# Routing of a two-half mixture of experts: earlier places, weights by tanh, single-expert first landings

### What is the reference?

```python
logits = jnp.einsum('bsd,de->bse', x, gate_w) + gate_b
probs = jax.nn.softmax(logits, axis=-1)
top_probs, top_idx = jax.lax.top_k(probs, 2)
top_probs = top_probs / jnp.sum(top_probs, axis=-1, keepdims=True)
dispatch = jnp.sum(jax.nn.one_hot(top_idx, n_experts, dtype=x.dtype) * top_probs[..., None], axis=-2)
h1 = jnp.einsum('bsd,edh->bseh', x, w1)
h2 = jnp.einsum('bsd,edh->bseh', x, w2)
hidden = jax.nn.silu(h1) * h2
expert_out = jnp.einsum('bseh,eho->bseo', hidden, w3)
return jnp.einsum('bseo,bse->bso', expert_out, dispatch)
```

### Which lines change?

The softmax over the two chosen logits was exp(gap), plus 1, reciprocal and a product; it is now tanh(gap / 2), from which both weights come by one multiply-add each. Tanh is in the table set of silu, so the set is loaded once ahead of the experts. The second choice, the weights and the transposition of half 0 stand further up in run 3; of half 1, the logits, the second choice and the weights stand further up among the experts, and the low half of the tokens further down. The first landing of a half carries one expert, with a semaphore of its own, the next one carries one too, and the further landings are issued after the first has arrived.

```diff
--- before.py
+++ after.py
@@ -51,7 +51,7 @@
     {"skip": 0, "dtp": 1, "b": 2, "c": 2},
     {"skip": 1, "out": 0, "variance": 0, "xi": 1, "dtp": 2, "b": 3, "c": 3},
     {"skip": 1, "out": 0, "variance": 0, "xi": 1, "dtp": 2, "b": 3, "c": 3},
-    {"skip": 1, "out": 0, "centre": 1, "variance": 1, "gate": 2, "turn": 6},
+    {"skip": 1, "out": 0, "centre": 1, "variance": 1, "gate": 2, "turn": 4},
 ]
 ACT_AT = [
     {"silu": 2, "softplus": 3, "parts": 5},
@@ -63,7 +63,7 @@
     {},
     {"gated": 0, "scale": 1},
     {"gated": 0, "scale": 1},
-    {"gated": 0, "add": 1, "scale": 2, "logits": 3, "second": 4, "tokens": 4, "weights": 5, "parts": 5},
+    {"gated": 0, "add": 1, "scale": 2, "logits": 3, "second": 4, "weights": 4, "tokens": 5},
 ]
 POOL_AT = [
     {"dt": 2, "rest": 3, "low": 4},
@@ -73,9 +73,9 @@
 ]
 
 PE_LAST = {"states": 0, "out": 1, "centre": 2, "variance": 3, "gate": 5, "turn": 9}
-ACT_LAST = {"square": 2, "root": 3, "tokens": 5, "ratio": 7, "dispatch": 9}
+ACT_LAST = {"square": 2, "root": 3, "tokens": 6, "ratio": 7, "dispatch": 9}
 LAG = 3
-DVE_LAST = {"gated": 0, "add": 1, "scale": 4, "logits": 6, "second": 7, "tokens": 7, "weights": 9, "parts": 9}
+DVE_LAST = {"gated": 0, "add": 1, "scale": 4, "logits": 4, "second": 5, "weights": 7, "tokens": 9}
 
 TQ = T // 4
 
@@ -1107,9 +1107,9 @@
             act.activation(t.tokens[j][0:64, q * T:(q + 1) * T], x[64 * q:64 * q + 64, j * T:(j + 1) * T], ACT.Copy)\
                .then_inc(S("tokens"), 1)
 
-    def ratio_exp(j):
+    def ratio_tanh(j):
         act.wait_ge(S("gap"), j + 1)
-        act.activation(t.gap, t.gap, ACT.Exp).then_inc(S("ratio"), 1)
+        act.activation(t.gap, t.gap, ACT.Tanh, scale=0.5).then_inc(S("ratio"), 1)
 
     def dispatch_out(j):
         act.wait_ge(S("turned"), j + 1)
@@ -1160,10 +1160,10 @@
                 split(r + 1)
         if r == 0:
             gelu()
+    act.preload_act_table_set("silu_and_others")
+    ratio_tanh(0)
     tokens_high(0)
-    ratio_exp(0)
     dispatch_out(0)
-    act.preload_act_table_set("silu_and_others")
     for e in range(EXPERTS):
         silu_hidden(e)
         if e == ACT_LAST["square"]:
@@ -1175,9 +1175,7 @@
         if e == ACT_LAST["tokens"]:
             tokens_high(1)
         if e == ACT_LAST["ratio"]:
-            act.preload_act_table_set("natural_log_exp_and_others")
-            ratio_exp(1)
-            act.preload_act_table_set("silu_and_others")
+            ratio_tanh(1)
         if e == ACT_LAST["dispatch"]:
             dispatch_out(1)
     for e in range(EXPERTS):
@@ -1207,7 +1205,10 @@
 
     def weigh_act(n):
         pair = n // 2
-        pool.wait_ge(S(f"d_in{pair % 4}"), 16 * (pair // 4 + 1))
+        if n % EXPERTS == 0:
+            pool.wait_ge(S("d_first"), 16 * (n // EXPERTS + 1))
+        else:
+            pool.wait_ge(S(f"d_in{pair % 4}"), 16 * (pair // 4 + 1))
         pool.wait_ge(S("h1_act"), n + 1)
         part = t.act_h[n % ACTS]
         pool.tensor_tensor(part, part, wide(t.landing, n, 1), ALU.mult).then_inc(S("act_d"), 1)
@@ -1353,11 +1354,9 @@
 
         _, _, sent, _, weight, ratio = t.route_tiles(j)
         dve.wait_ge(S("ratio"), j + 1)
-        mark(dve.tensor_scalar(weight, t.gap, 1.0, None, ALU.add))
+        mark(dve.tensor_scalar(weight, t.gap, -0.5, 0.5, ALU.mult, ALU.add))
+        mark(dve.tensor_scalar(ratio, t.gap, 0.5, 0.5, ALU.mult, ALU.add))
         after()
-        mark(dve.reciprocal(weight, weight))
-        after()
-        mark(dve.tensor_tensor(ratio, t.gap, weight, ALU.mult))
         mark(dve.tensor_tensor(rows(sent), rows(t.first), spread(weight), ALU.mult))
         after()
         mark(dve.tensor_tensor(rows(t.second), rows(t.second), spread(ratio), ALU.mult))
@@ -1394,6 +1393,8 @@
             at = DVE_AT[r]
             for k in range(PAIRS):
                 inject(r, k)
+                if k == at.get("second"):
+                    pick_second(0)
                 for piece, w in PIECES:
                     if piece // 2 == k:
                         scan(r, piece, w)
@@ -1406,14 +1407,11 @@
                 if k == at.get("logits"):
                     logits(0)
                     pick_first(0)
-                if k == at.get("second"):
-                    pick_second(0)
+                if k == at.get("weights"):
+                    weigh(0)
+                    sum_dispatch(0)
                 if k == at.get("tokens"):
                     tokens_low(0)
-                if k == at.get("weights"):
-                    weigh(0)
-                if k == at.get("parts"):
-                    sum_dispatch(0)
         for e in range(EXPERTS):
             if e == DVE_LAST["gated"]:
                 gated(3)
@@ -1426,12 +1424,11 @@
                 pick_first(1)
             if e == DVE_LAST["second"]:
                 pick_second(1)
+            if e == DVE_LAST["weights"]:
+                weigh(1)
+                sum_dispatch(1)
             if e == DVE_LAST["tokens"]:
                 tokens_low(1)
-            if e == DVE_LAST["weights"]:
-                weigh(1)
-            if e == DVE_LAST["parts"]:
-                sum_dispatch(1)
             gate_hidden(e)
         for e in range(EXPERTS):
             gate_hidden(EXPERTS + e)
@@ -1492,6 +1489,12 @@
             sp.wait_ge(S("decay"), SP * 4)
         if pair >= 4:
             sp.wait_ge(S("act_d"), 2 * (pair - 4) + 2)
+        if i == 0:
+            for e, landed in ((0, "d_first"), (1, f"d_in{pair % 4}")):
+                sp.dma_start(wide(t.landing, 2 * pair + e, 1), t.d_rows[j][e:e + 1, :].to_broadcast([128, WIDE]))\
+                  .then_inc(S(landed), 16)
+            sp.wait_ge(S("d_first"), 16 * (j + 1))
+            return
         flat = t.d_rows[j][2 * i:2 * i + 2, :].rearrange("e c -> (e c)")
         sp.dma_start(wide(t.landing, 2 * pair, 2), flat.unsqueeze(0).to_broadcast([128, 2 * WIDE]))\
           .then_inc(S(f"d_in{pair % 4}"), 16)
```

### What did one profiled run look like?

One profiled execution on the slowest core, in us unless ns is written; L12 is line 12 of the kernel. 1 busy time (PEld: TensorE's weight loads), 2 busy tenths in 40 slices (PEclk: granted clock), 3 DMA queues, 4 the chain that ended last, 5 costly groups with the idle time before them and its releaser, 6 DMA issues.

```text
span 313.4 us, 2632 instructions; the slowest of 8 cores (301.6 to 313.4 us)
## 1 busy us (share of the span) xinstructions
PE 212.0 (68%) x804; PEld 74.2 (24%) x804; DVE 215.9 (69%) x233; ACT 149.1 (48%) x220; POOL 160.3 (51%) x100
## 2 busy tenths in 40 slices
PE   0098996963557467578748794749336697499993
PEld 0072342421225212115102330113001142133331
DVE  0646639789886779996997799876997237344442
ACT  1511593433375388845943677436302175233330
POOL 0027014005110266983599439989746335478882
PEclk9999999998599857695967687585555789599999
DMA  6999100000003995797069903994000653054510
GB/s 133 339 284 341 47 0 0 1 0 1 0 2 69 225 238 120 160 227 201 0 159 206 241 15 81 187 245 109 0 0 12 236 161 134 5 185 152 178 40 17
DMA packets 11857, 37.22 MB, mean 119 GB/s; under 512 B 1316, under 2 KB 3652, under 8 KB 11588
## 3 DMA queue, kind: packets, MB, share of 16 engines
q1 hardware_dynamic: 11844, 37.06, 45.5%
HBM read 34.11 MB, written 1.38 MB: 113 GB/s over the span
## 4 chain that ended last, share of the span: by engine, by line
PE 28%; DVE 27%; DMA 15%; issue 11%; ACT 10%; POOL 6%; SPq 1%; POOLq 0%; DVEq 0%; ACTq 0%
DMA arena<-dt_rows 11%; PE psum L599 5%; DVE arena L1266 5%; PE psum L903 5%; DVE psum L1258 4%; PE psum L894 4%; PE psum L895 3%; DMA arena<-in_xin 3%; POOL arena L1197 3%; DVE arena L458 3%; DVE arena L419 2%; PE psum L547 2%; ACT arena L1091 2%; PE psum L796 2%; DVE arena L450 2%
## 5 line engine op out<-in xcount | busy, mean ns | idle before, releaser
L1197 POOL TENSOR_TENSOR arena<-arena 128x1024 f32<-128x1024 f32 (+1 forms) x36 | 75.5, 2110 | 45.3 <-DVE arena L1266 43.9
L1266 DVE TENSOR_TENSOR_SCAN arena<-arena,psum 128x1024 f32<-128x1024 f32 (+1 forms) x36 | 73.3, 2047 | 7.7 <-ACT arena L1091 3.0
L1091 ACT ACTIVATE arena<-arena,neg_a 128x510 f32<-128x510 f32 x64 | 41.9, 709 | 31.9 <-DMA arena<-dt_rows 30.1
L1213 POOL TENSOR_TENSOR arena<-arena 128x512 f32<-128x512 f32 x32 | 40.3, 1266 | 24.9 <-ACT arena L1122 19.3
L1377 DVE TENSOR_TENSOR arena<-psum,arena 128x512 f32<-128x512 f32 x32 | 22.1, 691 | 34.6 <-POOL arena L1213 31.9
L1258 DVE TENSOR_TENSOR psum<-psum,arena 128x1024 f32<-128x1024 f32 x32 | 38.9, 1215 | 2.7 <-PE psum L829 2.6
L833 PE MATMUL psum<-arena,rsel 96*128 96x512 bf16 x48 | 20.0, 508 | 22.8 <-DVE arena L1266 18.6
L1122 ACT ACTIVATE arena<-psum 128x512 f32<-128x512 f32 x32 | 18.9, 596 | 30.2 <-PE psum L895 30.1
L852 PE MATMUL psum<-arena,pack 128*32 128x512 f32 x128 | 25.2, 871 | 11.8 <-POOL arena L1197 11.8
L894 PE MATMUL psum<-arena 128*128 128x512 f16 x64 | 26.7, 417 | 2.5 <-DVE arena L1266 2.5
L895 PE MATMUL psum<-arena 128*128 128x512 f16 x64 | 26.4, 412 | 0.0
(11 more groups left out here) (171 smaller groups left out, 333.5 us busy)
## 6 DMA issues: line engine op xcount, KB each, us to landing
arena<-dt_rows SPq DMA_DIRECT2D x32, 512.0 KB, 8.5
arena<-d_rows SPq DMA_DIRECT2D x16, 512.0 KB, 3.8
arena<-in_xin SPq DMA_DIRECT2D x8, 512.0 KB, 11.1
w_raw<-in_wmoe SPq DMA_DIRECT2D x1, 2048.0 KB, 21.9
arena<-arena SPq DMA_DIRECT2D x12, 128.0 KB, 7.8
pack<-in_params SPq DMA_DIRECT2D x1, 1178.0 KB, 17.0
dt_rows<-arena SPq DMA_DIRECT2D x4, 256.0 KB, 2.0
w<-in_w SPq DMA_DIRECT2D x1, 512.0 KB, 21.5
```

What stands on the lines that cost most here:

```text
L1091: act.activation(by_seq(wide(t.decay, n, 1))[:, :, 1:T], by_seq(wide(t.landing, n, 1))[:, :, 1:T], ACT.Exp, scale=core.neg_a[:, at:at + 1] ...
L1197: pool.tensor_tensor(part, part, t.cm[r % 2].unsqueeze(1).to_broadcast([128, w, WIDE]), ALU.mult).then_inc(S("ch"), w)
L1213: pool.tensor_tensor(part, part, wide(t.landing, n, 1), ALU.mult).then_inc(S("act_d"), 1)
L1266: dve.tensor_tensor_scan(wide(t.state, n, w), wide(t.decay, n, w), wide(t.dx_bank, n, w), 0.0, ALU.mult, ALU.add)\
```

### How long did it take before?

| what | value |
|---|---|
| time before, median of 3 runs | 313.32 us (312.85 to 314.25) |
| profiled execution: its own time | 315.48 us |
| profiled execution: span of the slowest core (core 7) | 313.4 us |
| spans of the 8 cores | 301.6 to 313.4 us |
| busy: TensorE, VectorE, ScalarE, GpSimd | 212.0, 215.9, 149.1, 160.3 us |
| share of the chain of waits: TensorE, VectorE, DMA, issue, ScalarE, GpSimd | 28, 27, 15, 11, 10, 6% |

### Faster or slower?

Change in run time: -2.8%.

| | before | after |
|---|---|---|
| time, median | 313.32 us (312.69 to 314.25) | 304.65 us (302.22 to 306.5) |
| ratio to before, 95% interval | | 0.972 [0.966, 0.978] |
| profiled execution: its own time | 315.48 us | 304.65 us |
| span of the slowest core | 313.4 us (core 7) | 302.7 us (core 2) |
| from the end of the last scan to the end of the last sum of experts: mean of the 8 cores (lowest to highest) | 66.2 us (64.2 to 68.6) | 57.0 us (56.6 to 57.6) |

What follows compares the result with a forecast made beforehand. The prediction took TensorE, fed by a chain, to pace the last quarter: 313.3 less 4.0 (half 0's landing) less 3.3 (half 1's routing) gave 306.0, taken as 306.3 us, range 302.5 to 310.

Steps and rivals of the forecast that it cites:

- term 1: GpSimd's 5.60 us wait for half 0's first landing vanishes and the first hidden product comes earlier; 4.0 us booked.
- term 2: Routing of half 1: both table loads go, 2.56 us, and part of the 2.57 us wait; 3.3 us booked in all.
- both table loads: ScalarE's two loads in half 1's routing, 1.28 us each, go; 2.56 us booked.
- the first hidden product: Held by the last gate product until 245.26, it was to move from 249.47 to about 245.5 us.
- Half 0's dispatch: To be summed some 5 us earlier, around 228.5 instead of 233.88 us.
- One small operation: For half 0's earlier dispatch, the prediction had two small operations leave, besides picking the second expert one scan ahead.
- The end kept its pace: The end was to stay paced by TensorE, one expert each 1.55 us, 0.69 busy and 0.86 idle of VectorE.
- The warning that the logits would hold VectorE: The logits moved up may hold VectorE for TensorE's gate product; given as the reason for taking 306.3 instead of 306.0.
- The first landing: Half 0's save and a landing of half the size should be done near 236 us, inside the state products.
- The way to end slower: Granted clock falls in the final experts, eight or nine taking 2.7 instead of 1.55 us, about 316; slower given 0.03.

### Why the prediction held, and where a step missed

The forecast was 306.3 us, between 302.5 and 310; the kernel took 304.65. Direction, size and range held. The sum had two terms: 4.0 us off because GpSimd would no longer stand 5.60 us ahead of the first landing of half 0's dispatch weights (term 1), and 3.3 us off in the routing of half 1 among half 0's experts (term 2). These two terms did not carry the weights that they were given, and that their sum came out near is partly luck: one was too large and the other too small. The stretch from the end of the last scan to the last sum of experts fell from 66.2 to 57.0 us on the mean of the eight cores. Its first part, up to TensorE's product for half 1's logits, fell from 14.02 to 12.15 us; the second, from there to the transposition of half 1's dispatch weights, from 12.82 to 7.41; the rest from 39.36 to 37.44. Term 1 bears on the first part, 1.9 us where 4.0 were booked; the routing of half 1, which is term 2, made the other 7.3 together with the clock behind it, where 3.3 were booked.

**The main cause is the earlier place of half 1's logits, second choice and weights among VectorE's products.** Moved alone in the old kernel, these places (with those of the tokens, to which the timelines leave nothing) brought the time from 313.67 to 305.76 us (ratio 0.980 [0.970, 0.990]); put back alone in the new one, they left 311.71 us (0.996 [0.991, 1.001]). The mechanism is a circle of queues. VectorE took the logits only behind its sixth hidden product (silu's output times the second projection); ScalarE's exp stood in its queue ahead of the silu of the ninth expert and waited there for the gap, the difference of the two chosen logits; that silu feeds the hidden product behind which VectorE was to sum the dispatch; and TensorE, in whose queue the transposition stands behind the projections of the tenth expert, stood 5.9 to 6.2 us for that sum on all eight cores before, and not at all after. During the stand its granted clock fell to half, and on core 7 the next two experts took 2.90 and 1.81 us instead of 1.55, another 1.6 us. The Trainium skill, "PSUM — Partial Sum Buffer", section "Engine vs sequencer instructions", says that the queues of ScalarE, VectorE and GpSimd are strictly first in, first out; the trace with half 1's places put back agrees, with two silus that start at 261.87 us, directly behind a tanh that had waited 4.14 us for the gap.

**Term 2, the routing of half 1, was booked at 3.3 us, for the wrong reason and too small.** The prediction took both table loads (2.56 us) and part of the wait for the gap. With exp and both loads of 1.28 us put back in the new order, the stretch from the last scan to the last sum of experts was 56.9 us on the mean, against 57.0 with tanh: with the new places the loads fall into ScalarE's idle time, and only 0.13 us of them shows, behind the transposition. The Trainium skill, "ScalarE: Activation LUTs", section "What ACT_TABLE_LOAD costs", gives about 1283 ns for a load, which the trace shows too, and about 2.66 us for a switch with its drain; here the silu started 0.01 us after the second load's end, and two switches, with exp, cost 0.13 us, so the measurement decides. The pair of loads around the normalization's root, behind the fourth expert, stands in both kernels. What the term should have held is TensorE's stand ahead of the transposition, which the prediction never read: putting the places of half 1 back cost 6.1 us of the stretch, and making them alone in the old kernel saved 7.9. Whether tanh pays where those places are old was not run by itself, but two timelines give an estimate: from TensorE's product for the logits to the transposition it took 12.6 to 12.9 us on the cores of the old kernel, and 11.2 with tanh and the old places of half 1. The rest of the change lies ahead of this part or behind it, so there tanh, without the loads and with one operation less, was worth about 1.6 us.

**Term 1, the landing of half 0, was booked at 4.0 us and is worth 1.4 to 1.9.** The wait of 5.60 us did vanish, and the first hidden product moved as forecast, from 8.4 us behind the last scan on core 7 before to 4.1 on every core after. But core 7 was the slowest core, and one of those that waited longest; over the eight cores the product stood 4.8 to 8.7 us behind the scan before, 6.6 on the mean, so 2.5 us was the gain even at that point. And not all of that reached the end: with only half 0's old places put back, the stretch grew by 1.4 us on the mean and the time by 1.6, since on several cores TensorE made up the late start by half 1's transposition (on one, the first product came 1.9 us later and the transposition 20.3 us after the scan, against 19.1 to 20.2). Part of the 1.4 us was the change's own wait for the first landing before the next is issued, which held GpSimd a second time on five cores: where that wait was longest, 4.7 us, the transposition came 24.2 us after the scan, and on a core whose first product was only 0.6 us earlier it came at 20.9. The other effect of half 0's places is that the cores come together: the stretch ran from 57.2 to 61.6 us with them put back, and from 56.6 to 57.6 with everything.

**Steps that held, and smaller misses.** Half 0's dispatch was to be summed some 5 us earlier; counted from the last scan it was 6.6 us earlier on every core (13.8 us ahead of its end instead of 7.2). One small operation of VectorE left each routing, not two: three became two. The end kept its pace of 1.55 us an expert. The warning that the logits would hold VectorE for TensorE's product came true, a wait of 2.00 us; from that product to the transposition TensorE was idle for 0.66 us in all, so it cost at most that. **The first landing** of half 0's weights was forecast near 236 us and had arrived only at about 239.5; it did no harm, as GpSimd was busy until 243.27. With the first landings back to two experts the stretch was 56.9 us, against 57.0 with one. **The way to end slower**, a fall of the granted clock in the final experts, did not occur: on the profiled core the clock was 1.00 from 250 to 290 us, and on all eight cores it was at full from 6.4 us behind the last scan, at the latest, until TensorE's last product.

### What carries over to other kernels?

When engines feed each other in a ring, look for the longest idle time of the one that paces the end, here TensorE ahead of the transposition, and follow it back through each queue to the instruction that stands too late; moving the logits and what hangs on them two places up saved 7.9 us of the stretch, and taking two table loads and a landing wait of up to 5.9 us away only 1.3 more. A wait read on the slowest core need not be as long on the others: reading the same row on all cores, from a common event such as the last scan, would have shown 2.5 us on the mean instead of 4.3. And what a table load costs hangs on the order around it: an estimated 1.6 us went with tanh in the old order, and 0.1 in the new one, where the next activations were waiting for TensorE anyway.

### What did the hardware show that was not expected?

Half the bytes did not land in half the time. The view of transfers after, on core 2, of the stretch from 225 to 290 us (columns: transfers, KB each, median us from issue to landing):

```profile
arena<-d_rows SPq DMA_DIRECT2D x14, 512.0 KB, 5.4
arena<-d_rows SPq DMA_DIRECT2D x4, 256.0 KB, 4.8
```

The landings of one expert took a median of 4.8 us against 5.4 for those of two; over the eight cores the medians are 3.4 to 4.8 and 3.8 to 5.4. In the kernel before, where all landings carry two, they are 3.7 to 5.1. The first one was issued at 233.61 us, and the queue, which waits for it, issued the next at 239.56:

```profile
233.61 0.81 SPq L1494 DMA_DIRECT2D arena<-d_rows  x2
239.56 20.15 SPq L1499 DMA_DIRECT2D arena<-d_rows  x7
```

Whether this is a fixed part of a landing's time or the eight cores landing together was not tried.
